# The product that returns the packed scores, one fold part later in TensorE's order

**Profile.** One profiled execution on the slowest core, in us unless ns is written; L12 is line 12 of the kernel. 1 busy time (PEld: TensorE's weight loads), 2 busy tenths in 40 slices (PEclk: granted clock), 3 DMA queues, 4 the chain that ended last, 5 costly groups with the idle time before them and its releaser, 6 DMA issues. The chain is left out here.

```text
span 1886.3 us, 24320 instructions
## 1 busy us (share of the span) xinstructions
PE 1637.3 (87%) x5844; PEld 1000.7 (53%) x5844; DVE 1530.3 (81%) x4353; ACT 1268.2 (67%) x1824; POOL 1113.7 (59%) x980
## 2 busy tenths in 40 slices
PE   7997799999999999999999999955888798953998
PEld 6784355555555555555555555542333354532786
DVE  5663899999999999999999999967899989516122
ACT  2336998888898888898888898703767667621000
POOL 2333777777787877877777777835235484300620
PEclk9998999999999999999999999977999999966899
DMA  7576899999999999999899999615243131130576
GB/s 190 188 255 248 348 346 342 337 342 349 348 346 341 341 343 348 353 350 339 334 343 348 353 341 340 221 49 176 73 169 96 62 101 52 56 135 1 142 214 173
DMA packets 150089, 463.78 MB, mean 246 GB/s; under 512 B 33530, under 2 KB 103439, under 8 KB 141526
## 3 DMA queue, kind: packets, MB, share of 16 engines
q1 hardware_dynamic: 105730, 369.34, 51.8%
q0 software_dynamic: 33792, 83.86, 14.9%
q10 hardware_dynamic: 10448, 9.26, 1.5%
HBM read 428.84 MB, written 51.65 MB: 255 GB/s over the span
## 5 line engine op out<-in xcount | busy, mean ns | idle before, releaser
L752 POOL DMA_INDIRECT near<-node_table,column x576 | 726.6, 1261 | 220.4 <-issue 156.8
L723 ACT ACTIVATE seen<-adj 128x5120 bf16<-128x5120 f32 (+1 forms) x128 | 462.0, 3609 | 2.0
L718 ACT ACTIVATE seen<-adj 128x8192 bf16<-128x8192 f32 x64 | 450.0, 7031 | 15.8 <-PEq L333 9.8
L645 PE MATMUL p_f<-adj,fold_diag 128*128 128x512 f32 x768 | 391.5, 619 | 10.4 <-PEq L333 9.5
L645 PE MATMUL p_f<-half,fold_diag 128*128 128x512 f32 x640 | 300.0, 600 | 0.0
L665 PE MATMUL p_o<-near,ident 128*128 128x256 f32 x1280 | 294.0, 386 | 3.1 <-DVE near L567 3.1
L665 PEld LDWEIGHTS p_o<-near,ident 128*128 128x128 f32 x1280 | 248.3, 194 | 64.8 <-issue 32.9
L1330 ACT ACTIVATE ex<-logit,top 128x64 f32<-128x64 f32 x528 | 176.0, 337 | 47.4 <-DVE top L1257 47.3
L1496 POOL TENSOR_TENSOR slice_sum<-slice_sum,sw 128x512 f32<-128x512 f32 x65 | 84.2, 1295 | 192.0 <-DVE sw L1267 180.1
L567 DVE TENSOR_TENSOR near<-near,w 128x1280 f32<-128x1280 f32 x128 | 185.2, 1488 | 2.2
L645 PEld LDWEIGHTS p_f<-half,fold_diag 128*128 128x128 f32 x640 | 117.2, 191 | 124.0 <-issue 124.0
(11 more groups left out here) (316 smaller groups left out, 2622.2 us busy)
## 6 DMA issues: line engine op xcount, KB each, us to landing
adj<-in_adj SPq DMA_DIRECT2D x64, 4096.0 KB
slice_weights_t<-sw_t SPq DMA_DIRECT2D x66, 256.0 KB, 2.1
big<-slice_weights_t SPq DMA_DIRECT2D x66, 256.0 KB, 3.0
near<-node_table,column POOLq DMA_INDIRECT x576
node_table<-row_out SPq DMA_DIRECT2D x64, 132.0 KB, 3.5
resid<-residual_rows SPq DMA_DIRECT2D x64, 132.0 KB, 3.3
near<-node_table SPq DMA_DIRECT2D x64, 132.0 KB
x_rows<-resid SPq DMA_DIRECT2D x64, 128.0 KB, 2.6
```

Of the source, the lines that this page charges most:

```text
L645: mm = pe.matmul(p_f[u][:, side * SPAN:(side + 1) * SPAN], fold_diag[:, g * P:(g + 1) * P], src[:, block * SPAN:(block + 1) * SPAN], start ...
L718: nc.scalar.activation(seen[:], adj[:, u, :], ACT.Sign, accum_out=count[:, tile:tile + 1]).then_inc(counted, 1)
L723: nc.scalar.activation(seen[:, at], adj[:, tile % 2, at], ACT.Abs, accum_out=totals[:, part, tile:tile + 1]).then_inc(counted, 1)
L752: pool.indirect_dma_start(out=near[:, tile % NEARS * SLOTS + k, :], out_offset=None, in_=node_table, in_offset=bass.IndirectOffsetOnAxis(a ...
```

**Timings so far.**

- time, median of 3 runs: 1890.05 us (1887.13 to 1892.64)
- profiled execution, its own time: 1888.13 us
- its span in the trace: 1886.3 us
- mean granted TensorE clock: 0.954
- TensorE matmul busy: 1637.3 us (87%)
- VectorE busy: 1530.3 us (81%)
- ScalarE busy: 1268.2 us (67%)
- GpSimd busy: 1113.7 us (59%)

**Reference program.**

```python
h = (x @ W.T).reshape(n, H, D)                     # n = 8192, H = 8, D = 32
s_src = jnp.einsum('nhd,hd->nh', h, a_src)
s_dst = jnp.einsum('nhd,hd->nh', h, a_dst)
attn = s_src[:, None, :] + s_dst[None, :, :]
attn = attn + adj_matrix[:, :, None] * We[:, 0] + be
mask = (adj_matrix > 0)[:, :, None]
attn = jnp.where(mask, attn, -jnp.inf)
attn = jax.nn.leaky_relu(attn, ALPHA)
attn = jax.nn.softmax(attn, axis=1)
h_out = jnp.einsum('ijh,jhd->ihd', attn, h).reshape(n, H * D)
return h_out + x @ Wr.T + br
```

**Change tried.** In every step of TensorE's loop, part 4 of the fold of the next tile is issued ahead of `bring_back` instead of behind it. `bring_back` and `send_columns` then follow each other with nothing between them. No instruction is added or taken out.

```diff
                             if folds:
                                 fold(i + 1, range(2, 4))
+                            if folds:
+                                fold(i + 1, range(4, 5))
                             if 0 <= i - 2 < NT:
                                 bring_back(i - 2)
-                            if folds:
-                                fold(i + 1, range(4, 5))
                             if i < NT:
                                 send_columns(i)
                             if folds:
                                 fold(i + 1, range(5, PARTS - 2))
```

**Effect.** New time over old: 0.9973, so close to no change.

| | before | with the change |
|---|---|---|
| time, median (runs) | 1887.13 us (15) | 1884.13 us (15) |
| lowest to highest | 1884.91 to 1896.00 us | 1878.68 to 1891.20 us |
| profiled execution, its own time | 1888.13 us | 1885.81 us |
| its span in the trace | 1886.3 us | 1884.0 us |

The ratio to the kernel before is 0.9973, with a 95% interval of 0.9961 to 0.9985. Of 1887.13 us this is 5.1 us less, between 2.8 and 7.4. By the medians alone it is 3.0 us and by the means of the 15 runs 4.6 (1888.8 and 1884.2 us), all inside that interval. The forecast was 1886.5 us, within 0.3%.

The account below looks back on a forecast made before the run. VectorE was taken to bound the edge stage. 33 late tiles x 0.12 us = 4 us off 1890, of which DMA may keep a part, gave 1886.5 us, 8 times in 10 between 1881 and 1892.

Parts of the forecast that it names:

- VectorE sets the pace: Edge stage, 220 to 1220 us: VectorE was taken as the pacing engine, busy 972 of 1000 us against TensorE's 935.
- the win is the sending product's and not the filled idle's: Sending product no longer held by a fold part until 915.14 with payload complete at 914.83; TensorE's sum of work unchanged.
- the returning product would come no later, or at no cost,: A fold part of 0.93 us fits TensorE's idle of 1.23 us; slips of some tenths cost nothing, L910 starting 0.9 us later.
- The way to a slower kernel that the prediction named: Late returning product holds L910 by 0.2 us in 24 to 40 tiles: 5 to 8 us more; slower by over 0.3%: 0.10.
- 0.12 us a tile: At copy L870: VectorE wins 0.12 us in a tile of the late kind, its copy 0.33 us behind L914 against 0.21.
- The number of tiles, put at 33: Of the 40 row tiles without a negated diagonal, most seemed of the late kind, say 33.
- The negated tiles indeed won nothing: 24 of 64 row tiles negate the diagonal; the one read copies 0.22 us behind L914, with nothing to win.
- The DMA kept nothing of the gain: In the edge stage, the DMA share of 0.91 may keep a part of the gain; no size given.
- The forecast of 3.6 us less: Whole kernel: 33 x 0.12 = 4 us, 0.2% of 1890, of which DMA may keep a part; predicted time 1886.5 us.

**Why the prediction was right, but for one tile and the count.**

**The main cause.** Two small products of TensorE stand in each step: the returning one (`bring_back`, L680), which VectorE reads at L910, and the sending one (`send_columns`, L676), which VectorE reads in a copy (L870). VectorE sets the pace of the edge stage. In the kernel before, TensorE had begun a fold part when the sending product's data (payload) became complete, and the product had to stand behind it. In 38 of 62 tiles that held the copy, 0.33 us behind the instruction ahead of it (L914) instead of 0.21. With the two small products side by side the sending one starts 0.06 us after its data, no copy is late, and the period of those tiles went from 16.67 to 16.54 us. 38 tiles x 0.12 us is 4.6 us; the distances from L914 to L870 fell by 4.7 us in sum, and the time by 5.1 us (2.8 to 7.4) in the first set of runs and by 3.8 (1.3 to 6.2) in a second set, 12 runs of the change beside 23 of the kernel before.

**That VectorE sets the pace** was right. With a second fold part put between the two products the sending product came 0.86 us later, the period grew by 0.82 to 0.85 us, and the kernel took 1936.74 us in one run against a median of 1889.93.

**That the win is the sending product's and not the filled idle's** was right. With the idle filled but another part left between the products the kernel took 1888.93 us, 0.9996 of the kernel before (0.9984 to 1.0009), at a period of 16.66 us. With the products side by side and nothing in the idle the period was 16.53 us, and the kernel took 0.9988 (0.9972 to 1.0003) and, in a second set of runs, 0.9986 (0.9973 to 1.0000) of the time before. So the period shows it; the times alone leave room for a worth of the filled idle of a few microseconds. The sending product's weights were loaded while the fold part ahead of it still ran. In the kernel before:

```profile
914.22 1.08 PE L645 MATMUL p_f<-adj,fold_diag 128*128 128x512 f32 x2
...
914.87 0.46 PEld L676 LDWEIGHTS p_off<-payload,own 128*128 128x128 f32 x2 [0.40 <-DVE payload L866]
...
915.14 0.29 PE L676 MATMUL p_off<-payload,own 128*128 128x9 f32 x2
```

The Trainium skill, in "TensorE: Matmul & The Clock Gate" under "The mechanism", says that matrix products start and end strictly in program order, while a weight load into the background weight buffer may be pulled ahead of a product still running. This trace agrees: the weight load began 0.04 us after payload was complete at 914.83, but the product started at 915.14, when the fold part ahead of it let it in.

**That the returning product would come no later, or at no cost,** held in 61 of 62 tiles: it starts 0.25 to 0.30 us behind the start of L904, which makes its data, as before the change. That holds in the negated tiles too (24 of the 64, which take an extra small product that negates the diagonal). Their idle of 0.86 to 0.91 us seemed too short for a part of 0.93 us, but up to 0.06 us of it was left, as the part costs 0.86 us behind another part. The exception is the second step of the stage, which missed. TensorE was behind there, the product came 1.52 us behind L904 instead of 0.57, and its reader L910 waited 0.59 us:

```profile
232.25 0.21 DVE L904 TENSOR_TENSOR spare_dst<-mask,near 128x56 f32<-128x56 f32 x1
...
233.77 0.32 PE L680 MATMUL p_spare<-spare_dst,owner 128*128 128x56 f32 x2
...
234.13 0.21 DVE L910 TENSOR_TENSOR z<-score,p_spare 128x56 f32<-128x56 f32 x1 [0.59 <-PE p_spare L680]
```

The way to a slower kernel that the prediction named, a late returning product that holds L910, therefore exists, once in 62 tiles, and not in 24 to 40.

**The sizes.** 0.12 us a tile was right. The number of tiles, put at 33, was low: 38 copies were late before. The negated tiles indeed won nothing, as their payload is complete about 0.12 us later behind L904, when TensorE is nearly free again and the copy isn't held. The DMA kept nothing of the gain: at a DMA share of 0.90 the period fell by 0.13 us, all of the delay. The forecast of 3.6 us less is a little short of the 4.1 us by which the middle of the stage (57 tile periods, 947.99 to 943.86 us) shrank, and lies in the interval of both sets of runs. At the stage's end 3.3 us were left. Ahead of the fourth tile 0.6 us were lost, the second step's wait among them. In the last period 0.4 us more went: TensorE adds up a tile (L665) there ahead of a returning product that VectorE waits for, and it begins at a granted clock of 0.50 (1.2 GHz). In the changed kernel the clock rose to full 5.6 us into that work and not 4.8 us, and the product came 6.04 us behind L904 instead of 5.60. That the time itself came so near is partly luck: the median of the kernel before was 1890.05 us over the 3 runs from which the forecast was made and 1887.13 over 15, a difference nearly as large as the gain.

**The profile's page could not have shown it.** VectorE's busy share is 81% before and after, and the waits view names 0.2 us of waiting at the copy. The Trainium skill, in "Perfetto Trace Analysis" under "Optimization Strategy", says to look for gaps between instructions on the engine that limits and to find what they wait for. Here the gap is 0.12 us, and it shows only when the same pair of instructions is compared between tiles in which the product was held and tiles in which it wasn't.

**What to carry to other kernels.**

When the pacing engine reads a small product of an engine that has slack, put nothing between that product and the arrival of its data: idle of the other engine costs nothing, but one started block does, and here a block of 0.86 us more in each tile cost 47 us in all. A block put ahead of a wait is free as long as it ends before that product's reader needs it. A gain of this kind is a tenth of a microsecond a tile, so compare distances between starts tile by tile, and don't go by busy shares or by sums of waits.

**What the runs showed of the hardware.**

The end of the kernel scatters more than the change is worth. From the last L904 to the end of the span it took 631.3 us in the kernel before, 632.3 and 637.7 in two profiles of the changed one, 635.0 with the idle filled but a part between the products, 631.9 and 634.1 with nothing ahead of them: 6 us of spread behind a stage whose own end repeated within 0.6 us (1251.71 and 1252.28 us with the change). Runs of one kernel spread over 7 to 15 us. With 12 runs against 23 the interval was still 5 to 6 us wide, enough to show the change's 3.8 us (1.3 to 6.2) and not to tell it from 2.6 us. The usual tile period repeated to 0.01 us between profiles (16.53 and 16.54 us), so that one profile shows the 0.12 us of a tile.
